# Mask products one unit ahead of the edge products, with smaller head pieces, in a graph layer with residual and norm

**Profile.** How to read it: one execution, slowest core, us unless ns; L and a number is a source line. 1 busy time by engine, 2 the same in 40 slices (tenths; PEclk the granted TensorE clock), 3 DMA queues, 4 the chain that set the end, 5 groups by cost and what they waited for, 6 DMA issues and landing times.

```text
span 162.7 us, 1964 instructions; the slowest of 8 cores (162.0 to 162.7 us)
## 1 busy us (share of the span) xinstructions
PE 157.0 (96%) x728; PEld 127.7 (78%) x728; DVE 133.7 (82%) x133; ACT 133.3 (82%) x122; POOL 0.8 (0%) x8
## 2 busy tenths in 40 slices
PE   7999999999999999999999999999999999999990
PEld 2568688878888888888888888888888888889990
DVE  0689989898899999999999987798777979984363
ACT  4475999999899999999999999889889099997100
POOL 1000000000000000000000000000000000000000
PEclk9999999999999999999999999999999999999999
DMA  5999999999889999999899777667666523500011
GB/s 122 203 314 315 358 337 308 306 306 320 260 230 329 305 311 305 332 318 338 294 364 290 264 264 246 248 246 258 252 258 222 197 109 109 213 0 0 0 36 38
DMA packets 8075, 38.75 MB, mean 238 GB/s; under 512 B 896, under 2 KB 1536, under 8 KB 4608
## 3 DMA queue, kind: packets, MB, share of 16 engines
q1 hardware_dynamic: 7776, 38.28, 72.2%
q10 hardware_dynamic: 288, 0.33, 0.7%
HBM read 38.08 MB, written 0.52 MB: 237 GB/s over the span
## 4 chain that ended last, share of the span: by engine, by line
PE 86%; DMA 6%; SPq 3%; DVE 2%; ACT 1%; issue 0%; DVEq 0%
PE edge_ps L578 17%; PE edge_ps L580 17%; PE edge_ps L579 17%; PE mask_ps L567 16%; PE mask_ps L568 16%; DMA raw<-adj 6%; SPq L278 2%; PE node_out_ps L586 1%; PE edge_out_ps L586 1%; SPq L257 1%; DVE adj_lo L417 1%; ACT adj_hi L348 1%; DVE normed L467 0%; DVE stats L529 0%; PE mask_ps L600 0%
## 5 line engine op out<-in xcount | busy, mean ns | idle before, releaser
L417 DVE TENSOR_TENSOR adj_lo<-raw,adj_hi 128x2048 fp32r<-128x2048 f32 (+2 forms) x41 | 74.7, 1821 | 7.3 <-ACT adj_hi L348 6.9
L348 ACT ACTIVATE adj_hi<-raw 128x2048 fp32r<-128x2048 f32 (+2 forms) x41 | 62.8, 1536 | 9.1 <-DMA raw<-adj 5.9
L339 ACT ACTIVATE relu_out<-raw 128x2048 bf16<-128x2048 f32 x32 | 60.6, 1894 | 0.0
L578 PE MATMUL edge_ps<-adj_hi,x_hi 128*128 128x512 f32 (+1 forms) x140 | 52.6, 376 | 0.5 <-DVE adj_lo L417 0.4
L580 PE MATMUL edge_ps<-adj_hi,x_lo 128*128 128x512 f32 (+1 forms) x140 | 52.0, 371 | 0.0
L579 PE MATMUL edge_ps<-adj_lo,x_hi 128*128 128x512 f32 (+1 forms) x140 | 52.0, 371 | 0.0
L567 PE MATMUL mask_ps<-mask,x_hi 128*128 128x512 f32 x128 | 50.2, 393 | 0.0
L568 PE MATMUL mask_ps<-mask,x_lo 128*128 128x512 f32 x128 | 49.9, 390 | 0.0
L410 DVE TENSOR_SCALAR mask<-raw 128x2048 fp32r<-128x2048 f32 (+2 forms) x41 | 40.5, 989 | 7.8 <-PE mask_ps L568 7.0
L578 PEld LDWEIGHTS edge_ps<-adj_hi,x_hi 128*128 128x128 f32 x140 | 26.4, 188 | 6.8 <-DVE adj_lo L417 2.4
L580 PEld LDWEIGHTS edge_ps<-adj_hi,x_lo 128*128 128x128 f32 x140 | 26.4, 188 | 4.6
(11 more groups left out here) (37 smaller groups left out, 27.4 us busy)
## 6 DMA issues: line engine op xcount, KB each, us to landing
raw<-adj SPq DMA_DIRECT2D x27, 1024.0 KB, 6.9
x_stage<-x SPq DMA_DIRECT2D x7, 512.0 KB, 8.8
raw<-adj SPq DMA_DIRECT2D x6, 512.0 KB, 11.5
raw<-adj SPq DMA_DIRECT2D x7, 256.0 KB, 7.4
params_sb<-params SPq DMA_DIRECT2D x1, 320.0 KB, 8.6
raw<-adj ACTq DMA_DIRECT2D x1, 256.0 KB, 3.4
x_own<-x SPq DMA_DIRECT2D x1, 256.0 KB, 8.2
out<-normed SPq DMA_DIRECT2D x1, 256.0 KB, 2.1
```

Source lines behind the costliest of these rows:

```text
L339: act.activation(relu_out[:, g % 2], raw[:, g % RAW_RING], ACT.Relu, scale=NEG_SCALE, accum_out=neg_sums[:, g:g + 1]).then_inc(negatives_a ...
L348: act.activation(adj_hi[:, g % SPLIT_RING, span], raw[:, g % RAW_RING, span], ACT.Copy).then_inc(hi_ready, 1)
L417: dve.tensor_tensor(adj_lo[:, g % SPLIT_RING, span], raw[:, g % RAW_RING, span], adj_hi[:, g % SPLIT_RING, span].bitcast(F32), ALU.subtrac ...
L578: pe.matmul(into[:, rows], x_tile(x_hi, u, t), hi, start=first and t == t0, stop=False)
```

**Old kernel.**

- median of 3 runs: 165.03 us (164.76 to 165.19)
- profiled execution, its own time: 164.52 us
- its span on the slowest core (core 3): 162.7 us; the other cores 162.0 to 162.7
- busy: TensorE, VectorE, ScalarE: 157.0, 133.7, 133.3 us
- granted TensorE clock: 1.000 on core 3, 0.997 to 1.000 on the others
- DMA: 38.75 MB, 238 GB/s over the span

**Computes.**

```python
def ref(x, adj):                       # w_node: 256 x 128, w_edge: 128 x 128
    pos = (adj > 0); neg = (adj < 0)
    node = concat([pos @ x, neg @ x], axis=1) @ w_node + b_node
    edge = (adj @ x) @ w_edge + b_edge
    return layernorm(x + relu(node) + edge)
```

**Change tried.** From unit 5 on (`AHEAD_FROM`), TensorE runs the mask products of unit g + 1 before the edge products of unit g, and VectorE makes the mask of g + 1 before `adj_lo` of g. In every unit the products with `adj_hi` come first and those with `adj_lo` last, with a wait of their own. The third unit comes in 4 pieces, not 2, and x of the first and third unit comes in smaller pieces between those of `adj`. The matmuls are the same in number and size.

```diff
-HEAD = [4, 4, 2, 2, 2]
+HEAD = [4, 4, 4, 2, 2]
-X_PIECES = [P, 3 * P, 4 * P] + [8 * P] * 7
+X_PIECES = [P, P, 2 * P, 2 * P, 2 * P] + [8 * P] * 7
+X_BY_PIECE = (0, 2)
+AHEAD_FROM = len(HEAD)
...
@@ ScalarE
                 for i in range(len(pieces(g))):
-                    if g == 0:
+                    if g in X_BY_PIECE:
+                        for n in x_due(g, i):
+                            round_x(n)
+                    if g >= AHEAD_FROM:
                         for n in x_due(g, i):
                             round_x(n)
                     round_adj(g, i)
-                    if g > 0:
+                    if g < AHEAD_FROM and g not in X_BY_PIECE:
                         for n in x_due(g, i):
                             round_x(n)
@@ VectorE
-                    mask_positive(g, i)
+                    if g <= AHEAD_FROM:
+                        mask_positive(g, i)
+                    if g >= AHEAD_FROM and g + 1 < ALL and i == 0:
+                        for n in x_due(g, len(pieces(g)) - 1):
+                            split_x(n)
+                        mask_positive(g + 1, 0)
                     split_adj(g, i)
...
@@ TensorE
-            def times_adj(into, g, t0, t1, s0=0, s1=SUBS, first=False, last=False):
+            def times_adj(into, g, t0, t1, lo_due, s0=0, s1=SUBS, first=False, last=False):
                 for t in range(t0, t1):
                     hi = adj_hi[:, g % SPLIT_RING, cols(t, t + 1)][:, rows]
+                    pe.matmul(into[:, rows], x_tile(x_hi, u, t), hi, start=first and t == t0, stop=False)
+                    pe.matmul(into[:, rows], x_tile(x_lo, u, t), hi, start=False, stop=False)
+                pe.wait_ge(lo_ready, lo_due)
+                for t in range(t0, t1):
                     lo = adj_lo[:, g % SPLIT_RING, cols(t, t + 1)][:, rows]
-                    pe.matmul(into[:, rows], x_tile(x_hi, u, t), hi, start=first and t == t0, stop=False)
-                    pe.matmul(into[:, rows], x_tile(x_hi, u, t), lo, start=False, stop=False)
-                    mm = pe.matmul(into[:, rows], x_tile(x_lo, u, t), hi, start=False, stop=last and t == t1 - 1)
+                    mm = pe.matmul(into[:, rows], x_tile(x_hi, u, t), lo, start=False, stop=last and t == t1 - 1)
                 return mm
...
+            def mask_whole(g):
+                b, u = order[g]
+                pe.wait_ge(x_lo_ready, x_needed(g, TILES))
+                pe.wait_ge(mask_ready, through(g))
+                times_mask(mask_ps[b], mask[:, g % MASK_RING], u, 0, TILES)
+
             for g in range(SPLIT_FROM):
                 b, u = order[g]
+                if g == AHEAD_FROM:
+                    mask_whole(g)
+                if g >= AHEAD_FROM:
+                    mask_whole(g + 1)
                 for i, (t0, t1) in enumerate(pieces(g)):
-                    pe.wait_ge(x_lo_ready, x_needed(g, t1 - 1))
-                    pe.wait_ge(mask_ready, piece(g, i))
-                    times_mask(mask_ps[b], mask[:, g % MASK_RING], u, t0, t1)
-                    pe.wait_ge(lo_ready, piece(g, i))
-                    times_adj(edge_ps[b], g, t0, t1, first=(u, t0) == (0, 0),
+                    if g < AHEAD_FROM:
+                        pe.wait_ge(x_lo_ready, x_needed(g, t1 - 1))
+                        pe.wait_ge(mask_ready, piece(g, i))
+                        times_mask(mask_ps[b], mask[:, g % MASK_RING], u, t0, t1)
+                    pe.wait_ge(hi_ready, piece(g, i))
+                    times_adj(edge_ps[b], g, t0, t1, piece(g, i), first=(u, t0) == (0, 0),
                               last=(b, u, t1) == (0, UNITS - 1, TILES)).then_inc(split_used, 1)
...
-            mask_whole(ALL - 3)
+            mask_whole(ALL - 2)
             first_half(ALL - 3)
-            mask_whole(ALL - 2)
             mask_whole(ALL - 1)
             first_half(ALL - 2)
```

More of the change, by code:

```diff
@@ L237, in x_due @@
         def x_due(g, i):
-            if g == 0:
-                t0, t1 = pieces(0)[i]
-                return range(x_needed(0, t0 - 1), x_needed(0, t1 - 1))
-            if i == len(pieces(g)) - 1 and g + 1 < ALL:
+            if g in X_BY_PIECE:
+                t0, t1 = pieces(g)[i]
+                return range(x_needed(g, t0 - 1), x_needed(g, t1 - 1))
+            if i == len(pieces(g)) - 1 and g + 1 < ALL and g + 1 not in X_BY_PIECE:
                 return range(x_needed(g, TILES), x_needed(g + 1, TILES))
@@ L274, in load_in_pieces @@
                         continue
-                    if g == 0:
-                        for n in x_due(0, i):
+                    if g in X_BY_PIECE:
+                        for n in x_due(g, i):
                             load_x(n)
@@ L286, in _ @@
             for g in range(ALL):
-                if g > 0:
+                if g not in X_BY_PIECE:
                     for n in range(x_needed(g - 1, TILES), x_needed(g, TILES)):
@@ L624, in _ @@
                     project_edge(1)
-            def mask_whole(g):
-                pe.wait_ge(mask_ready, through(g))
-                times_mask(mask_ps[LAST], mask[:, g % MASK_RING], order[g][1], 0, TILES)
             def first_half(g, last=False):
-                pe.wait_ge(lo_ready, through(g))
-                return times_adj(edge_ps[LAST], g, 0, TILES, 0, HALF, last=last)
+                pe.wait_ge(hi_ready, through(g))
+                return times_adj(edge_ps[LAST], g, 0, TILES, through(g), 0, HALF, last=last)
             def second_half(g, first=False, last=False):
-                return times_adj(rest_ps, g, 0, TILES, HALF, SUBS, first=first, last=last)
-            pe.wait_ge(x_lo_ready, x_needed(ALL - 1, TILES))
-            mask_whole(ALL - 3)
+                return times_adj(rest_ps, g, 0, TILES, through(g), HALF, SUBS, first=first, last=last)
+            mask_whole(ALL - 2)
             first_half(ALL - 3)
-            mask_whole(ALL - 2)
             mask_whole(ALL - 1)
```

**Predicted.** The prediction took TensorE to bound the kernel. Most of the head's 2.1 us loss would be won, then mostly waited away at units 6 to 8, leaving +0.2 us: 165.2 us, between 163.9 and 166.2.

**Effect.** The edit cost 1.0% of the run time.

The changed kernel takes 166.92 us (median of 11 runs, 165.64 to 169.07) against 165.03 us (11 runs, 164.43 to 165.77). The ratio is 1.0100, 95% interval 1.0076 to 1.0124: slower by 1.25 to 2.05 us.

The account below looks back on a forecast made before the run.

Parts of the forecast that it names:

- TensorE bounds the kernel, 0.227 us a matmul, and there are no holes to fill behind the head: From the seventh microsecond on, 512-column matmuls follow every 0.227 us, 4.53 us a unit; behind the head no holes.
- Masks ahead are wanted one edge group, 2.72 us, earlier: Running masks ahead asks for each mask 12 matmuls, 2.72 us, earlier; unit 8's at 42.0 us without head gain.
- The small pieces and adj_lo last take away most of the 2.1 us that the head loses: Head, 6.33 to 44.72 us: about 2.1 us lost, nearly all to five adj_lo waits; the change removes most.
- The landing of unit 8 sets the loss, 1.0 us on the slowest core; TensorE stops until about 43.0 us: Unit 8: transfer awaited until 41.78 us, mask made until 43.01 us; TensorE stops and this core ends 1.0 us later.
- Other cores are better off, so +0.2 us is the likeliest: Units 6 to 8: where unit 8 lands a microsecond sooner, the sum is about zero; overall +0.2 us expected.

**Why the prediction was wrong.**

The prediction was 165.2 us, between 163.9 and 166.2. Measured were 166.92 us against 165.03, by the ratio 1.0% more than before (0.76 to 1.24%).

The cause, outright: from unit 5 on the new order wants each unit's mask, and with it the unit's `adj` and x, 2.72 us sooner, at the one stretch of the kernel where the transfers were just in time. TensorE stops at unit 6 on every core, for 0.78 to 2.46 us. What TensorE loses between 29 and 48 us rises from 0.26 to 2.02 us on the mean of the eight cores, and what it loses behind 48 us is the same as before. With the order of before, the new pieces and adj_lo last, the kernel took 164.57 us and no core stopped there; with the order ahead only from unit 12 it took 164.58 us. With the new order and the old pieces it took 167.34 us.

Point by point:

- *TensorE bounds the kernel, 0.227 us a matmul, and there are no holes to fill behind the head.* Right; the distance between matmuls is the same after. So running ahead could win nothing behind the head, and where it came without waits, from unit 12, it left the time as it was (ratio 0.9992).
- *Masks ahead are wanted one edge group, 2.72 us, earlier.* Right, and the decisive step. On core 2 the mask of unit 6 was ready 1.8 us before its use in the old order; it is 1.8 us late in the new one, though its own time moved by 0.3 us only.
- *The small pieces and adj_lo last take away most of the 2.1 us that the head loses.* Mis-sized. The waits for adj_lo are nearly gone, but waits for masks and `x_lo` stand in their place: what TensorE loses ahead of 29 us fell only from 1.74 to 1.43 us on the mean of the eight cores. Pieces and adj_lo last without the new order moved the time by a ratio of 0.9979 (0.9949 to 1.0009). In the longest of these waits (core 5, 1.04 us in front of a mask product of unit 1) VectorE itself had waited 1.09 us for the piece of `adj` to land; for the others this is not shown.
- *The landing of unit 8 sets the loss, 1.0 us on the slowest core; TensorE stops until about 43.0 us.* This is the step that failed, and the main one. In the changed kernel the stop came at unit 6 first, and at unit 8 only core 6 waited, 0.42 us before a weight load. The same arithmetic on the old trace's unit 6 would have shown it for every core: there the mask lay ready for 1.51 to 1.81 us, and the shift is 2.72 us. It was done for unit 8 of one core alone. When the mask of unit 6 was made from data already there, the wait did go on to units 7 and 8 and the kernel took 166.22 us, so the mechanism was right, but the size was not: +1.25 to +2.05 us were measured where +1.0 us was the most that was granted.
- *Other cores are better off, so +0.2 us is the likeliest.* Wrong, since the time is that of the slowest of eight. The old order left every core 1.5 us or more between the masks of units 6 to 8 and their use, and this hid how differently the transfers land; the new order has no such reserve, and each core's late transfer reaches its end. The spans lay within 0.7 us of each other before and within 2.1 us after, one core with a lowered clock left aside.
- *Not foreseen: the clock.* On the core that stopped for 2.46 us the matmuls stood 0.43 us apart for three microseconds soon after, which cost about 1.6 us more. The Trainium skill, "TensorE: Matmul & The Clock Gate", Part 1, says that the engine's default is the throttled state and that activity releases it, and gives 426.7 ns between starts for 512 columns in that state. The trace's 0.43 us agrees.

What stays open: with the masks of units 6, 7 and 8 made from data already there the kernel still took 166.54 us. The mean span of its eight cores is 163.0 us, between the 164.1 of the changed kernel and the 161.9 of the old order with the new pieces, each in one execution; so by these the landing of `adj` of these three units accounts for about half of the loss. Its trace shows the waits that remain, for the x of unit 8 on six cores and at units 11 to 14 on some, and none for adj_lo behind the head. The diff also moves the rounding of x ahead of `adj_hi`; a kernel that leaves x at its old place was not tried, so how much of the loss is due to x is not known. The later waits fit with loads that start later (that of unit 14 at 59.6 us on the mean, with the old order at 57.1), since ScalarE, held up by x, frees the buffers later; that is argued from the times and not shown by a run.

**What to carry to other kernels.**

Before a consumer is moved ahead by one step, subtract the shift from the time that each of its inputs lies ready, for every stage and every core, and take the worst: a reserve that looks like idle buffer time is what keeps late transfers from the end of the kernel. With eight cores the worst core is the likely case, not the mean. Look also at what else the reordering puts ahead: an operand that is waited for early holds up the pass behind it, and with it the buffer that this pass frees. And a wait for a derived operand may hide a wait for its data: reordering the products then only moves it to another operand.

**What the runs showed of the hardware.**

One stop of TensorE of 2.46 us was followed, not at once but 0.6 us after the matmuls had begun again, by some three microseconds at the lower clock (granted 1.00 until 35.4 us, then 0.50, and 1.00 again from 38.9 us; 0.43 us between matmuls); a stop of 1.80 us on core 2 at the same place was not. This was seen once, on one core of one execution. And the same 1 MB transfer of unit 6 was at VectorE's hand at times that differ by 2.0 us between the eight cores of one execution (31.43 to 33.44 us, each from its own core's start; VectorE stood idle for it on both of the cores at the ends of this range).
